# A graph attention layer's products in float32 operands instead of float16 halves

**Trace summary.** How to read it: one execution, slowest core, us unless ns; L and a number is a source line. 1 busy time by engine, 2 the same in 40 slices (tenths; PEclk the granted TensorE clock), 3 DMA queues, 4 the chain that set the end, 5 groups by cost and what they waited for, 6 DMA issues and landing times. The chain is left out here.

```text
span 1321.0 us, 32358 instructions
## 1 busy us (share of the span) xinstructions
PE 1213.4 (92%) x10208; PEld 876.6 (66%) x10208; DVE 1120.8 (85%) x2914; ACT 955.2 (72%) x2132; POOL 402.3 (30%) x327
## 2 busy tenths in 40 slices
PE   3878999999999999999999999999999999999765
PEld 1555767767676777767677676767667676767543
DVE  3866989989888998988899898989889898989774
ACT  3887877868686886878688786968878696876221
POOL 2214143240514324151432415142242515122212
PEclk9888999999999999999999999999999999999877
DMA  7111111011111100111110011111101111100000
GB/s 223 45 57 57 25 42 49 20 31 56 40 56 40 54 20 22 56 40 56 40 56 24 24 48 40 56 40 56 39 25 31 40 56 40 40 18 17 1 17 16
DMA packets 56656, 56.34 MB, mean 43 GB/s; under 512 B 7328, under 2 KB 51488, under 8 KB 56608
## 3 DMA queue, kind: packets, MB, share of 16 engines
q1 hardware_dynamic: 56608, 55.74, 14.9%
HBM read 22.15 MB, written 8.39 MB: 23 GB/s over the span
## 5 line engine op out<-in xcount | busy, mean ns | idle before, releaser
L477 ACT ACTIVATE pT<-pt_ps 128x512 f32<-128x512 f32 x512 | 304.7, 595 | 117.3 <-PE pt_ps L932 113.8
L468 ACT ACTIVATE p<-z,nmax 128x512 f32<-128x512 f32 x512 | 369.2, 721 | 10.6 <-DVE nmax L671 9.0
L671 DVE CUSTOM_DVE_ANT_0 z<-s_ps,mask 128x512 f32<-128x512 f32 x512 | 342.1, 681 | 14.3 <-issue 9.2
L932 PE MATMUL pt_ps<-ident,p 128*128 128x128 f32 x2048 | 312.4, 275 | 2.2 <-ACT pT L477 2.1
L932 PEld LDWEIGHTS pt_ps<-ident,p 128*128 128x128 f32 x2048 | 257.7, 143 | 54.6 <-issue 5.6
L925 PE MATMUL s_ps<-qkp 96*128 96x512 f16 x512 | 198.1, 387 | 25.7 <-DVE nmax L671 23.8
L947 PE MATMUL o_ps<-pT,v 128*32 128x256 f32 x2048 | 134.6, 386 | 2.8 <-ACT pT L477 2.8
L426 POOL TENSOR_SCALAR ve<-mv 128x4 f32<-128x4 f32 x64 | 12.4, 193 | 339.3 <-DVE mv L721 339.2
L726 DVE TENSOR_SCALAR res<-res,mv,rstd 128x256 f32<-128x256 f32 x256 | 102.2, 461 | 13.4 <-POOL rstd L430 12.0
L387 POOL TENSOR_TENSOR xt_l<-xt,xt_h 128x1024 f16<-128x1024 f32 x16 | 34.3, 2141 | 244.2 <-ACT xt_h L483 244.2
L405 POOL TENSOR_TENSOR qk<-qk 128x512 f16<-128x512 f32 x64 | 74.9, 1171 | 109.2 <-ACT qk L490 109.2
(11 more groups left out here) (123 smaller groups left out, 2596.8 us busy)
## 6 DMA issues: line engine op xcount, KB each, us to landing
qkp<-qk SPq DMA_DIRECT2D x384, 64.0 KB, 2.0
xt<-xT SPq DMA_DIRECT2D x16, 512.0 KB, 4.2
xr<-x SPq DMA_DIRECT2D x16, 512.0 KB, 3.3
out<-res SPq DMA_DIRECT2D x16, 512.0 KB, 3.2
zm<-adj SPq DMA_DIRECT2D x1, 1024.0 KB, 8.8
eT<-adjT SPq DMA_DIRECT2D x1, 1024.0 KB, 10.9
pT<-wq SPq DMA_DIRECT2D x1, 256.0 KB, 2.8
pT<-wk SPq DMA_DIRECT2D x1, 256.0 KB, 3.0
```

What stands on the lines that cost most here:

```text
L468: act.activation(p[:, u % RING, :], z[:, u % RING, :], ACT.Exp, bias=nmax[:, u:u + 1], scale=-1.0, accum_out=sum_p[:, sum_column(u):sum_co ...
L477: act.activation(pT[:, grp % 2, g, :, P * (t % 2):P * (t % 2) + P], pt_ps[u % 2][:].rearrange("p (k q) -> p k q", k=NT), ACT.Copy).then_in ...
L671: dve.tensor_tensor_reduce(z[:, u % RING, :], s_ps[u % 2][:], mask[:, t, :], -SCORE, -FAR, ALU.add, ALU.min, nmax[:, u:u + 1]).then_inc(z_ ...
L932: mm = pe.transpose(pt_ps[u % 2][:, P * k:P * k + P], p[:, u % RING, P * k:P * k + P], ident[:])
```

**Starting point.**

| | before |
|---|---|
| median of three runs | 1320.28 us |
| the profiled execution's span | 1321.0 us |
| TensorE matmul busy | 1213.4 us (92%) |
| TensorE weight load busy | 876.6 us (66%) |
| VectorE busy | 1120.8 us (85%) |
| ScalarE busy | 955.2 us (72%) |
| GpSimd busy | 402.3 us (30%) |

**Computes.**

```python
def _L2_gnn_ref(x, adj, W, a_src, a_dst):
    Wh = jnp.einsum('bnd,de->bne', x, W)
    e_src = jnp.einsum('bnd,d->bn', Wh, a_src)
    e_dst = jnp.einsum('bnd,d->bn', Wh, a_dst)
    logits = e_src[:, :, None] + e_dst[:, None, :]
    logits = jnp.where(logits >= 0, logits, NEG_SLOPE * logits)
    mask = (adj == 0)[None, :, :]
    logits = jnp.where(mask, -jnp.inf, logits)
    attn = jax.nn.softmax(logits, axis=-1)
    attn = jnp.nan_to_num(attn, nan=0.0)
    out = jnp.einsum('bnm,bmd->bnd', attn, Wh)
    return out
...
x = _layernorm(x + _L0_gnn_ref(x, adj, ...), axis=-1)
x = _layernorm(x + _L1_gnn_ref(x, adj, L1_gnn_W, L1_gnn_b), axis=-1)
x = _layernorm(x + _L2_gnn_ref(x, adj, L2_gnn_W, L2_gnn_a_src, L2_gnn_a_dst), axis=-1)
x = _layernorm(x + _L3_gnn_ref(x, adj, L3_gnn_W, L3_gnn_b), axis=-1)
```

**Change tried.** In layer 2 the transposed input `x2T`, the projected features `wh`, the transposed exponentials `eT`, the weights `wg` and the folded vectors `wab` are kept in float32. Each of the four products that use them (the row of destinations `db`, the column of sources `s`, the projection `wh` and the output `yo`) is one product for each block of the contraction instead of three. VectorE's low halves of `x2T`, `wh` and `eT` are gone; ScalarE's evictions stay, and write float32. The constant factors of the float16 form are gone, and so is this weight's split in the setup.

```diff
-        wab_h = sb("wab_h", [P, 2, NC, P], F16)
-        wab_l = sb("wab_l", [P, 2, NC, P], F16)
+        wab = sb("wab", [P, 2, NC, P], F32)
+        wg = sb("wg", [P, NC, D], F32)
...
-        t_ = {L: sb(f"x{L}T", [P, 2, NC, N], F16) for L in (1, 2, 3)}
+        t_ = {L: sb(f"x{L}T", [P, 2, NC, N], F16) for L in (1, 3)}
+        x2T = sb("x2T", [P, NC, N], F32)
-        wh = sb("wh", [P, 2, NT, D], F16)
+        wh = sb("wh", [P, NT, D], F32)
-        eT = sb("eT", [P, 2, NT, N], F16)
+        eT = sb("eT", [P, NT, N], F32)
...
-            "wh": (wh_lo, 2, lambda k: k + 1), "ta": (eT_lo, NT, lambda k: k + 1),
+            "wh": (wh_ready, 2, lambda k: k + 1), "ta": (eT_ready, NT, lambda k: k + 1),
...
+        bank_read["t2"] = (xT_hi[2], 2, lambda k: k + 1)
...
-            def wh_low(b, i):
-                dve.wait_ge(wh_hi, count(2, b, i + 1))
-                dve.scalar_tensor_tensor(wh[:, 1, 2 * i:2 * i + 2, :].rearrange("p t d -> p (t d)"),
-                                         side_bank("wh", i)[:], 1.0 / WS,
-                                         wh[:, 0, 2 * i:2 * i + 2, :].rearrange("p t d -> p (t d)"),
-                                         ALU.mult, ALU.subtract).then_inc(wh_lo, 1)
-
-            def eT_low(b, t):
-                dve.wait_ge(eT_hi, count(NT, b, t + 1))
-                dve.scalar_tensor_tensor(eT[:, 1, :, P * t:P * t + P],
-                                         side_bank("ta", t)[:].rearrange("p (k q) -> p k q", k=NT), ES,
-                                         eT[:, 0, :, P * t:P * t + P], ALU.mult, ALU.subtract).then_inc(eT_lo, 1)
-
...
-                    pairs = [q for k in range(NC) for q in split_pairs(t_[2][:, 0, k, o], t_[2][:, 1, k, o],
-                                                                       wab_h[:, 0, k, 0:1], wab_l[:, 0, k, 0:1])]
+                    pairs = [(x2T[:, k, o], wab[:, 0, k, 0:1]) for k in range(NC)]
...
-                project(bank, "2", i, t_[2][:, 0], t_[2][:, 1]).then_inc(wh_done, 1)
+                for t in (2 * i, 2 * i + 1):
+                    o = slice(P * t, P * t + P)
+                    pairs = [(x2T[:, k, o], wg[:, k, :]) for k in range(NC)]
+                    mm = product(bank[:, D * (t % 2):D * (t % 2) + D], pairs)
+                mm.then_inc(wh_done, 1)
...
-                pairs = [q for k in range(NT) for q in split_pairs(eT[:, 0, k, o], eT[:, 1, k, o],
-                                                                   wh[:, 0, k, :], wh[:, 1, k, :])]
+                pairs = [(eT[:, k, o], wh[:, k, :]) for k in range(NT)]
```

More of the change, by code:

```diff
@@ L31 @@
 WS = 1024.0
-ES = 1024.0
 AXS = 4.0
@@ L50 @@
                "x_high1": [168], "ax_high1": [173, 177], "xT_high1": [170, 171], "xT_high2": [193, 193],
-               "xT_high3": [228, 234], "exp_gat": [208, 208, 210, 210], "wh_high": [202, 204],
-               "eT_high": [210, 210, 212, 215], "x_high3": [226], "ax_high3": [234, 234]},
+               "xT_high3": [228, 234], "exp_gat": [208, 208, 210, 210], "wh_evict": [202, 204],
+               "eT_evict": [210, 210, 212, 215], "x_high3": [226], "ax_high3": [234, 234]},
     "vector": {"row_max": [64 + u for u in UNIT], "evict_qk": [24, 31, 39, 44], "sum_inverse": [99, 133],
@@ L55 @@
                "apply0": [166, 166], "xT_low1": [170, 172], "ax_low1": [172, 177], "add_mi1": [177, 180],
[1 row of a table removed]
[1 row of a table added]
                "neighbour_max": [201, 201, 201, 201], "logit_max": [201], "logits": [205, 205, 209, 209],
-               "wh_low": [204, 206], "eT_low": [210, 210, 210, 215], "add_yo": [216, 219], "mean_var2": [220],
+               "add_yo": [216, 219], "mean_var2": [220],
                "apply2": [224, 224], "xT_low3": [229, 234], "ax_low3": [234, 234], "add_mi3": [234, 234],
@@ L105, in build @@
         w_lo = sb("w_lo", [P, NW, NC, D], F16)
-        names = ["q", "k", "v", "o", "1i", "1j", "2", "3i", "3j"]
+        names = ["q", "k", "v", "o", "1i", "1j", "3i", "3j"]
         WH = {n: w_hi[:, i] for i, n in enumerate(names)}
@@ L163, in build @@
         einv = sb("einv", [P, NT], F32)
-        eT = sb("eT", [P, 2, NT, N], F16)
+        eT = sb("eT", [P, NT, N], F32)
         early_rows = ax[3][:].rearrange("p w c n -> p (w c n)").bitcast(F32)
         b_row = early_rows[:, 0:2 * D].rearrange("p (l d) -> p l d", l=2)
-        wab_row = early_rows[:, 2 * D:4 * D]
-        wab = wab_row.rearrange("p (a c q) -> p a c q", a=2, c=NC)
         a_and_w = t_[3][:].rearrange("p w c n -> p (w c n)").bitcast(F32).rearrange("p (r d) -> p r d", d=D)
         ab = a_and_w[:, 0:2, :]
-        wg = a_and_w[:, 2:4, :]
         stage_w = pT[:].rearrange("p a g k q -> p (a g k q)")[:, 0:NW * NC * D].rearrange(
@@ L176, in build @@
         stage_adj = zm[:].bitcast(I32)
-        stage_adjT = eT[:].rearrange("p w t n -> p (w t n)").bitcast(I32).rearrange("p (t n) -> p t n", t=NT)
+        stage_adjT = eT[:].bitcast(I32)
         edge = aT[:]
@@ L217, in build @@
         mi_done, mi_ready, mj_done, mj_ready = two("mi_done"), two("mi_ready"), two("mj_done"), two("mj_ready")
[L218 to L221, removed]
+        xT_done, xT_hi = ({L: sem(f"{name}{L}") for L in (1, 2, 3)} for name in ("xT_done", "xT_hi"))
+        xT_lo = {L: sem(f"xT_lo{L}") for L in (1, 3)}
+        db_done, zm_ready, s_col_done, scol_ready, wh_done, wh_ready = (
+            sem("db_done"), sem("zm_ready"), sem("s_col_done"), sem("scol_ready"), sem("wh_done"), sem("wh_ready"))
         m_step, nm2_ready, zs_ready, lz_ready, e_ready, einv_step, einv_ready = (
@@ L224, in build @@
             sem("einv_ready"))
-        ta_done, eT_hi, eT_lo, yo_done, y2_ready = (
-            sem("ta_done"), sem("eT_hi"), sem("eT_lo"), sem("yo_done"), sem("y2_ready"))
+        ta_done, eT_ready, yo_done, y2_ready = sem("ta_done"), sem("eT_ready"), sem("yo_done"), sem("y2_ready")
         def count(per, b, k=0):
@@ L256, in build @@
             bank_read[f"mj{L}"] = (mj_ready[L], 2, lambda k: k + 1)
-        for L in (1, 2, 3):
+        for L in (1, 3):
             bank_read[f"t{L}"] = (xT_lo[L], 2, lambda k: k + 1)
+        bank_read["t2"] = (xT_hi[2], 2, lambda k: k + 1)
         xT_used = {1: mi_done[1], 2: wh_done, 3: mi_done[3]}
@@ L311, in _ @@
             order = {n: i for i, n in enumerate(names)}
-            for n in ("q", "k", "v", "o", "1i", "1j", "2", "3i", "3j"):
+            for n in names:
                 sp.dma_start(stage_w[:, order[n]],
@@ L319, in _ @@
             sp.dma_start(stage_adjT, adjT.rearrange("(t p) j -> p t j", p=P)).then_inc(adj_loaded, 16)
-            sp.dma_start(wg, w_gat.rearrange("(c p) o -> p c o", p=P)).then_inc(row_loaded, 16)
+            sp.dma_start(wg[:], w_gat.rearrange("(c p) o -> p c o", p=P)).then_inc(row_loaded, 16)
             for to, row in ((ab[:, 0, :], a_src), (ab[:, 1, :], a_dst), (bo_row[:], b_out),
@@ L524, in xT_high, with wh_evict @@
                 act.wait_ge(xT_used[L], count(2, b))
-                act.activation(t_[L][:, 0, c, :], side_bank(f"t{L}", c)[:], ACT.Copy).then_inc(xT_hi[L], 1)
-            def wh_high(b, i):
+                to = x2T[:, c, :] if L == 2 else t_[L][:, 0, c, :]
+                act.activation(to, side_bank(f"t{L}", c)[:], ACT.Copy).then_inc(xT_hi[L], 1)
+            def wh_evict(b, i):
                 act.wait_ge(wh_done, count(2, b, i + 1))
                 act.wait_ge(yo_done, count(2, b))
-                act.activation(wh[:, 0, 2 * i:2 * i + 2, :].rearrange("p t d -> p (t d)"), side_bank("wh", i)[:],
-                               ACT.Copy, scale=1.0 / WS).then_inc(wh_hi, 1)
+                act.activation(wh[:, 2 * i:2 * i + 2, :].rearrange("p t d -> p (t d)"), side_bank("wh", i)[:],
+                               ACT.Copy).then_inc(wh_ready, 1)
             def exp_gat(b, t):
@@ L539, in exp_gat, with eT_evict @@
                                accum_out=esum[:, t:t + 1]).then_inc(e_ready, 1)
-            def eT_high(b, t):
+            def eT_evict(b, t):
                 act.wait_ge(ta_done, count(NT, b, t + 1))
                 act.wait_ge(yo_done, count(2, b))
-                act.activation(eT[:, 0, :, P * t:P * t + P],
+                act.activation(eT[:, :, P * t:P * t + P],
                                side_bank("ta", t)[:].rearrange("p (k q) -> p k q", k=NT),
-                               ACT.Copy, scale=ES).then_inc(eT_hi, 1)
+                               ACT.Copy).then_inc(eT_ready, 1)
             def step(j):
@@ L560, in step @@
                         ax_high(b, 3, c)
-                    for t, b in due(j, slot, at["eT_high"]):
-                        eT_high(b, t)
+                    for t, b in due(j, slot, at["eT_evict"]):
+                        eT_evict(b, t)
                     for t, b in due(j, slot, at["exp_gat"]):
                         exp_gat(b, t)
-                    for i, b in due(j, slot, at["wh_high"]):
-                        wh_high(b, i)
```

(42 more changed lines are left out.)

**Forecast.** The prediction took TensorE to bound the loop: 1320 us before, plus 48 for dearer products in fourteen graphs, minus 15 for waits returned by removing VectorE work, gives 1353 us, with a range of 1334 to 1372.

**Effect.** The edit cost 3.5% of the run time.

| | before | after |
|---|---|---|
| median | 1319.66 us (4 runs) | 1366.66 us (4 runs, 1362.06 to 1369.85) |
| ratio, 95% interval | | 1.0351, 1.0316 to 1.0385 |
| span of the profiled execution | 1321.0 us | 1365.8 us |
| TensorE matmul busy | 1213.4 us | 1274.7 us |
| VectorE busy | 1120.8 us | 1050.3 us |

The kernel is 47 us slower where 33 had been forecast: 1353 us was predicted, with a range of 1334 to 1372. These are the lines of the page after that answer to those shown of before: the share of busy time in fortieths of the span, in tenths, and the clock granted to TensorE.

A forecast was written before the change was run, and what follows sets the result against it.

The forecast's parts named there:

- longer products: The layer's four products on TensorE in float32: 3.4 us more per graph, counted in full in fourteen graphs, 48 us.
- The price of a wide float32 product: TensorE, 256 columns: two instructions of 0.21 to 0.25 us, about 0.43, against 0.33 for the three float16 products replaced.
- The rival: Attention's narrow value products do not overlap, a float32 product costs 0.22 us, kernel about 1275 us; faster by over 0.3%: 0.07.
- The narrow products: Sources' column on TensorE: 24 instructions of about 0.06 us become 16 of about 0.11, plus 0.4 us per graph.
- the sum: Whole kernel: 1320 us before, plus 48 for dearer TensorE products, minus 15 for returned waits, gives 1353 us.
- VectorE's relief: Low halves removed from VectorE, 5.3 us per graph, return only waits of TensorE: 15 us credited in all.
- Loop and ends: Fourteen of sixteen graphs run beside another graph's attention and pay 3.4 us each in full; the last two do not.
- about cancel: In the last two graphs, shorter chains and longer products offset each other, so nothing is added.

**Why the prediction was right, and which term was too small.**

**The main cause.** TensorE paces the loop (busy for 73.9 of the 76.4 us of a step), and the same layer costs it more in float32 with one product than in float16 with three: 13.9 us per graph instead of 9.8, by the starts of the instructions. With the longer products alone, VectorE's low halves still computed and waited for, the kernel took 1384.6 us against 1320.1 before, 64.5 more. Dropping these low halves then returned 18.0 us, which gives 1366.7 us. That is the mechanism that was forecast; the forecast loss of 33 us was too small by 14.

**The price of a wide float32 product: right.** The prediction took it from the attention's product with the values, where one product in the source is two instructions, on the assumption that four of 32 columns run side by side, and got 0.43 us for 256 columns. In the kernel after, 16 such instructions of the layer's output start within 3.46 us, 0.216 each, so a product takes 0.433 us; the three float16 products took 3 x 0.109 = 0.327. With the output product alone in float32 the kernel took 1338.0 us, 17.8 more than before. The rival, in which the four do not overlap and a full product takes 0.22 us, would have made the kernel about 1275 us; the 0.433 us refute it. The Trainium skill, FP8 and Floating Point Precision, TensorE Precision Notes, says that true float32 takes four passes through the array; the trace agrees, for 256 columns in 0.433 us are 1039 periods of the 2.4 GHz granted here (clock 1.00 in the step), four for each column, and the float16 product's 0.109 us are about one.

**The narrow products: too small, and the step of the sum that failed.** The sources' column has moving operands of one column. The prediction took 0.06 us for each narrow float16 instruction, which is what the busy time of these groups in the trace before gives when it is divided by their count, and 0.11 for each in float32, which made plus 0.4 us per graph. For such short instructions busy time over count is not what one costs, contrary to the reading note given with the profile before: it holds the pipeline's latency, since one lasts 0.163 us in the trace and overlaps the next. By the starts they are 0.025 us apart in float16 and 0.107 in float32: 0.60 us became 1.71, plus 1.11. When these narrow products alone were put back into float16, on other data, a step fell by 1.11 us, and the kernel from 1366.7 to 1349.1 us. The sum had 6 us in fourteen graphs for what measured 17.6 over sixteen. The rest of the layer's products had been priced right: 3.4 us less 0.4 is 3.0, and the starts gave 4.12 less 1.11, also 3.0.

What makes a narrow float32 product this dear is not shown. The likely candidate is the load of its stationary operand, since one moving column leaves almost no time to hide it behind. This view of the kernel after shows the loads of the sources (16) and then of the projection:

```profile
704.81 1.86 PEld L924 LDWEIGHTS side_ps<-wab,x2T 128*128 128x128 f32 x16
706.59 1.60 PEld L924 LDWEIGHTS side_ps<-wg,x2T 128*128 128x128 f32 x8
```

The 16 loads start within 706.59 - 704.81 = 1.78 us, at the pace of the 16 narrow matmuls, while the 8 of the projection come at the pace of its 0.22 us matmuls. The two streams run in step and the view would look the same if the matmul set the pace; no run changed the load alone. The Trainium skill, TensorE: Matmul & The Clock Gate, Weight-path perf modes, says that the fast weight load is on for 128 weights unless the type is FP32, and its section on LDWEIGHTS gives columns / 1.2 ns for an ordinary load, 107 ns for 128; its section on the back-to-back gap has a floor of about 25 ns for narrow matmuls. The distances of the starts agree with both figures, 0.107 us in float32 and 0.025 in float16.

**VectorE's relief: the mechanism right.** The prediction credited 15 us, on the ground that VectorE is not the bound and only the waits behind its low halves come back. Left out of the float16 kernel, they returned 12.7 us (1320.1 to 1307.5); left out of the float32 one, 18.0 us. Of some 4.1 to 4.7 us of VectorE's busy time taken from a step, where the prediction counted 5.3, 0.7 to 0.9 us came back. TensorE's waits behind these halves fell from 19.7 us to 4.9 us behind ScalarE, which now releases the same instructions.

**Loop and ends.** The prediction counted fourteen steps at full price and let the last two graphs cancel. The distance between the evictions of x2T of the first and the fifteenth graph grew from 1063.8 to 1111.1 us (146.84 to 1210.64, and 142.30 to 1253.40), 47.3 us or 3.4 us per step. That 3.4 is also the prediction's figure for the longer products is chance, for the measured one is net of the relief. With the longer products alone this distance was 1122.2 us (139.46 to 1261.66), 58.4 more than before where the sum had 48, and dropping the low halves took 11.1 off it where the sum had 15. So in the fourteen steps the miss of 14 us is 10 of longer products, nearly all of it the narrow ones (0.7 us per graph), and 4 of relief. Behind the fifteenth graph's eviction the longer products alone added 9.6 us and the relief took 7.5 off, a net of 2.0: "about cancel" was right. The stretch ahead of the first eviction was 4.5 us shorter in the profiled execution, and the three parts sum to the profile's 44.8 us. Why the front was shorter is not settled: it varies among the kernels here from 139.5 to 147.6 us and does not follow the granted clock of the first 80 us, which was 0.89 for the longest but one as for the shortest.

**What to carry to other kernels.**

Price a change of data type on the engine that is full, by the distance of instruction starts in the trace, and not by the mean duration or a group's busy time over its count, for short instructions overlap most of their latency. One float32 product costs more here than three float16 ones (0.433 against 0.327 us for 256 columns), and in proportion most of all where the moving operand is narrow (0.214 against 0.075 us for one column); such products deserve a row of their own in the sum. Work taken off an engine that is not the bound returns little more than the waits that ended on it: here 12.7 us when VectorE's busy time fell by 66.7 us, and 18.0 us when it fell by 75.3.

**What was not expected of the hardware.**

A narrow float16 matmul with its full 128 x 128 weight load costs TensorE 0.025 us in a row of such matmuls, while each of the two instructions of a narrow float32 one costs 0.107 us, more than four times as much. The profile's mean durations of these loads, about 0.10 and 0.20 us, show neither number.
